# Projections by Strassen's seven block products in place of eight, q and k of all rows first and v after them

**Trace summary.** How to read it: one execution, slowest core, us unless ns; L and a number is a source line. 1 busy time by engine, 2 the same in 40 slices (tenths; PEclk the granted TensorE clock), 3 DMA queues, 4 the chain that set the end, 5 groups by cost and what they waited for, 6 DMA issues and landing times.

```text
span 3059.8 us, 61633 instructions
## 1 busy us (share of the span) xinstructions
PE 3018.5 (99%) x24578; PEld 2403.3 (79%) x24578; DVE 1827.1 (60%) x2694; ACT 1366.4 (45%) x2840; POOL 804.2 (26%) x523
## 2 busy tenths in 40 slices
PE   8999999999999899999999999999999999999998
PEld 5899988888888677777777777777788888878887
DVE  4489972211222788888888888888566433433332
ACT  2266652222221677777777777777222211111111
POOL 1011112000000344444444444446454101111110
PEclk9999999999999999999999999999999999999999
DMA  5643314333333343333333333332673000010100
GB/s 180 230 177 115 115 65 151 106 106 108 105 104 117 107 110 84 85 94 88 91 102 88 84 86 90 91 95 81 208 263 127 28 20 16 28 35 28 35 14 14
DMA packets 198177, 296.28 MB, mean 97 GB/s; under 512 B 28008, under 2 KB 105992, under 8 KB 196136
## 3 DMA queue, kind: packets, MB, share of 16 engines
q1 hardware_dynamic: 189060, 286.34, 30.0%
q0 software_dynamic: 576, 6.29, 0.6%
q10 hardware_dynamic: 8292, 0.05, 0.2%
HBM read 189.13 MB, written 102.18 MB: 95 GB/s over the span
## 4 chain that ended last, share of the span: by engine, by line
PE 64%; DMA 1%; DVE 1%; ACT 0%; issue 0%; POOL 0%; SPq 0%; DVEq 0%; POOLq 0%; ACTq 0%
PE b_po L1499 16%; PE b_ps L1470 12%; PE d_pf L1973 12%; PE d_po L1984 11%; PE b_tp_act L1482 7%; PE c_po L1746 4%; PE b_tp_dve L1482 3%; DMA c_ot<-o_t 1%; PE d_pt L1965 0%; DVE c_ol L1762 0%; DVE o_first_rest L1762 0%; ACT b_p L1438 0%; ACT c_oh L1707 0%; POOL d_y L1914 0%; DVE norm_st L983 0%
## 5 line engine op out<-in xcount | busy, mean ns | idle before, releaser
L1529 DVE TENSOR_REDUCE b_nm<-b_ps 128x1 f32<-128x1024 f32 x512 | 602.1, 1217 | 17.6 <-PE b_ps L1470 4.5
L1438 ACT ACTIVATE b_p<-b_ps,b_nm 128x1024 f32<-128x1024 f32 x512 | 564.6, 1112 | 29.2 <-DVE b_nm L1529 29.2
L1499 PE MATMUL b_po<-b_pt,b_v 128*64 128x256 f32 x4096 | 498.3, 385 | 0.8 <-DVE b_pt L1549 0.8
L1443 ACT ACTIVATE b_pt<-b_tp_act 128x512 f32<-128x512 f32 x512 | 307.9, 601 | 305.4 <-PE b_tp_dve L1482 305.4
L1549 DVE COPY b_pt<-b_tp_dve 128x512 f32<-128x512 f32 x512 | 351.5, 687 | 117.0 <-PE b_tp_dve L1482 116.9
L1482 PEld LDWEIGHTS b_tp_act<-ident,b_p 64*128 64x128 f32 x4096 | 311.5, 138 | 118.2 <-issue 100.6
L1499 PEld LDWEIGHTS b_po<-b_pt,b_v 128*64 128x64 f32 x4096 | 272.0, 136 | 128.5 <-ACT b_pt L1443 0.9
L1482 PE MATMUL b_tp_act<-ident,b_p 64*128 64x64 f32 x4096 | 347.6, 225 | 2.4 <-issue 2.4
L1482 PE MATMUL b_tp_dve<-ident,b_p 64*128 64x64 f32 x4096 | 348.0, 225 | 0.0
L1948 ACT ACTIVATE d_ge<-d_pf,b_t 128x512 f32<-128x512 f32 x128 | 88.2, 689 | 579.9 <-PE d_pf L1973 579.9
L1482 PEld LDWEIGHTS b_tp_dve<-ident,b_p 64*128 64x128 f32 x4096 | 311.8, 138 | 14.7
(11 more groups left out here) (302 smaller groups left out, 6115.9 us busy)
## 6 DMA issues: line engine op xcount, KB each, us to landing
b_raw_q<-q_t SPq DMA_DIRECT2D x124, 256.0 KB, 4.2
q_t<-p_qk SPq DMA_DIRECT2D x64, 256.0 KB, 2.0
k_t<-p_qk SPq DMA_DIRECT2D x64, 256.0 KB, 2.0
v_n<-p_vs SPq DMA_DIRECT2D x32, 512.0 KB, 3.2
b_v<-v_n SPq DMA_DIRECT2D x32, 512.0 KB, 3.9
b_raw_k<-k_t SPq DMA_DIRECT2D x124, 128.0 KB, 4.3
c_ot<-o_t SPq DMA_DIRECT2D x7, 2048.0 KB, 10.1
a_x<-x SPq DMA_DIRECT2D x32, 256.0 KB, 3.2
```

The costliest lines, as they stand in the source:

```text
L1438: act.activation(pr[k % 4][:], ps[k % 2][:], ACT.Exp, bias=nm[:, k % 4:k % 4 + 1], accum_out=rs[:, n:n + 1]).then_inc(exp_done, 1)
L1443: act.activation(dst, src, ACT.Copy).then_inc(t_out[0], 1)
L1499: mm = pe.matmul(po[rows, (blk % 2) * 2 * P:(blk % 2 + 1) * 2 * P], vt[u][:, kc, rows], pt[blk % 2][h][:, kc, :], start=(kc == 0), stop=(k ...
L1529: dve.tensor_reduce(nm[:, k % 4:k % 4 + 1], ps[k % 2][:], axis=AX.X, op=ALU.max, negate=True).then_inc(max_done, 1)
```

**Timings so far.**

| what | us |
|---|---|
| median of three runs | 3061.3 (3059.5 to 3061.43) |
| the profiled execution | 3061.68 |
| its span | 3059.8 |
| TensorE matmul busy | 3018.5 (99%) |
| TensorE weight load busy | 2403.3 (79%) |
| VectorE busy | 1827.1 (60%) |
| ScalarE busy | 1366.4 (45%) |
| projections, 453.0 to 1000.0 of the span | 547.0 |

**Reference program.**

```python
def _attention(x, W_qkv, W_out, b_out):
    qkv = x @ W_qkv                      # (4, 1024, 512) @ (512, 3072)
    q, k, v = jnp.split(qkv, 3, axis=-1) # 1024 columns each
    ...
    scale = DH ** (-0.5)
    attn = jnp.einsum('bqhd,bkhd->bhqk', q, k) * scale
    ...
x = _L0_cond_ref(x, ...)                 # the graph layer
x = x + g_msa * _attention(_modulate(_layernorm(x), sh_msa, sc_msa), W_qkv, W_out, b_out)
```

**Modification.** A row tile of 512 and a block of weights are cut into 2x2 blocks. From the four blocks of each operand three more are made by sums (`SUMS_W`, `SUMS_X`), all seven are split into high and rest, and seven products replace eight. In a unit of q and k (32 of them) every product is two groups of 6 matmuls with a 128x128 weight load and 256 moving columns. In a unit of v (16 of them) every product is 6 matmuls with 512 moving columns. Four results come out of each unit: ScalarE copies two PSUM states, VectorE makes the rest in five sums of a bank with an SBUF tile. The scaling of q moves to the weights. q and k of all eight tiles are made first, with the v weights over the place of the q and k weights afterwards; the high and rest blocks of the first six row tiles go to DRAM (14 x 512 floats for each of 128 partitions, 3.67 MB a tile) and come back for v. The loops over the batch are written out. The first tile's blocks and those of half of the q and k weights are made during the graph layer, the others in the projections.

```diff
+GROUPS = ((0, 2), (2, 4), (4, 6), (6, 7))
+SUMS_W = ((4, 2, 3, ALU.add), (6, 0, 2, ALU.subtract), (5, 4, 0, ALU.subtract), (2, 1, 5, ALU.subtract))
+SUMS_X = ((4, 2, 3, ALU.subtract), (3, 3, 0, ALU.subtract), (5, 2, 3, ALU.subtract), (6, 1, 5, ALU.subtract))
+def block_sum(dve, o, sums, n, sem, done):
+    out, a, b, op = sums[n]
+    if n:
+        dve.wait_ge(sem, done + n)
+    dve.tensor_tensor(flat(raw(o, out)), flat(raw(o, a)), flat(raw(o, b)), op).then_inc(sem, 1)
...
 def graph_attention(...):
+    W_HIGH = {10: (0, 0), 12: (0, 1), 13: (0, 2), 14: (0, 3), 16: (1, 0), 18: (1, 1), 19: (1, 2), 20: (1, 3)}
+    W_SUM = {9: (0, 0), 10: (0, 2), 16: (1, 0), 17: (1, 2)}
+    W_REST = {11: (0, 0), 13: (0, 1), 14: (0, 2), 15: (0, 3), 18: (1, 0), 19: (1, 1), 20: (1, 2), 21: (1, 3)}
+    X_HIGH = {25: 0, 27: 1, 28: 2, 29: 3}
+    X_SUM = {25: 0, 26: 2}
+    X_REST = {27: 0, 28: 1, 29: 2, 30: 3}
...
 def projections(...):
+    NG = B * S // 512
+    NQ = NG * PAIRS // 2
+    NV = NG * 2
+    V_TILES = (NG - 1, NG - 2) + tuple(range(NG - 2))
+    PRODUCTS = ((0, 0, p_a, True), (5, 5, p_b, True), (4, 3, p_d, True), (6, 4, p_e, True),
+                (1, 1, p_a, False), (2, 2, p_d, False), (3, 6, p_e, False))
...
 # SyncE
+            def kept_blocks(g):
+                sp.wait_ge(x_rest, 4 * g + 4)
+                o = x[g % 2]
+                for first, last, src in ((0, 7, o.high), (7, 11, o.rest_a), (11, 14, o.rest_b)):
+                    sp.dma_start(xs[g, :, first:last, :], src[:].bitcast(F32).rearrange("p s k n -> p s (k n)")).then_inc(xs_out, 16)
+            def loaded_blocks(j):
+                g = V_TILES[j]
+                sp.wait_ge(m_done, 7 * (NQ + 2 * j - 2))
+                sp.wait_ge(xs_out, 48 * (NG - 2))
+                o = x[(j + 1) % 2]
+                for first, last, dst in ((0, 7, o.high), (7, 11, o.rest_a), (11, 14, o.rest_b)):
+                    sp.dma_start(dst[:].bitcast(F32).rearrange("p s k n -> p s (k n)"), xs[g, :, first:last, :]).then_inc(xs_in[j % 2], 16)
...
 # TensorE
-                terms = [(lhs[i][c], rhs[j][c]) for i, j in ((1, 0), (0, 1), (0, 0)) for c in range(KC)]
+            def qk_product(g, p, wi, xi, out, start):
+                for i in range(2):
+                    terms = [(a[:, 0, c, i * P:(i + 1) * P], b_[:, 0, c, :])
+                             for a, b_ in ((rest(w[p], wi), high(x[g % 2], xi)), (high(w[p], wi), rest(x[g % 2], xi)),
+                                           (high(w[p], wi), high(x[g % 2], xi))) for c in range(2)]
+                    for n, (a, b_) in enumerate(terms):
+                        mm = pe.matmul(out[:, i * 256:(i + 1) * 256], a, b_, start=(start and i == 0 and n == 0), stop=(n == 5), skip_group_check=True)
+                return mm
+            def v_product(u, s, wi, xi, out, start):
+                terms = [(a[:, 0, c, s * P:(s + 1) * P], b_[:, 0, c, :])
+                         for a, b_ in ((rest(x[u], xi), high(wv, wi)), (high(x[u], xi), rest(wv, wi)),
+                                       (high(x[u], xi), high(wv, wi))) for c in range(2)]
+                for n, (a, b_) in enumerate(terms):
+                    mm = pe.matmul(out[:], a, b_, start=(start and n == 0), stop=(n == 5), skip_group_check=True)
+                return mm
+            for v in range(NQ + NV):
+                g, p = divmod(v, PAIRS // 2)
+                j, s = divmod(v - NQ, 2)
+                if v < NQ:
+                    if p == 0:
+                        pe.wait_ge(x_rest, 4 * g + 4)
+                    if g == 0:
+                        pe.wait_ge(w_rest, 4 * p + 4)
+                elif j >= 2 and s == 0:
+                    pe.wait_ge(xs_in[j % 2], 48 * (j // 2))
+                for step, (wi, xi, out, start) in enumerate(PRODUCTS):
+                    bank_free(v, step)
...
 # VectorE
+            for v in range(NQ + NV):
+                u = v % 2
+                total = total_qk if v < NQ else total_v
...
+                dve.tensor_tensor(total[:], p_b[:], slots[u][2][:], ALU.add).then_inc(sums, 1)
+                beside(v, 0)
...
+                dve.tensor_tensor(slots[u][1][:], p_d[:], total[:], ALU.add).then_inc(sums, 1)
+                beside(v, 1)
...
+                dve.tensor_tensor(slots[u][3][:], p_e[:], slots[u][1][:], ALU.add).then_inc(sums, 1)
+                beside(v, 2)
...
+                dve.tensor_tensor(slots[u][1][:], p_d[:], total[:], ALU.add).then_inc(sums, 1)
+                beside(v, 3)
...
+                dve.tensor_tensor(slots[u][2][:], p_e[:], total[:], ALU.add).then_inc(sums, 1)
+                beside(v, 4)
```

More of the change, by code:

```diff
@@ L991, in norm_statistics, with projections @@
     dve.tensor_scalar(var_eps[:], mean_var[:, :, 1], EPS, None, ALU.add).then_inc(var_ready, 1)
[L994 to L1002, removed]
+def projections(nc, block, chain, t, ident, mod_t, y, q_t, k_t, v_n, xs, pair0, place, base_operands, norm, graph):
+    NG = B * S // 512
+    NQ = NG * PAIRS // 2
+    NV = NG * 2
+    V_TILES = (NG - 1, NG - 2) + tuple(range(NG - 2))
+    V_ORDER = (0, 4, 5, 6, 1, 2, 3)
+    PAIR_AT = NQ + 8
+    Y0_AT, OUT_AT, Z_AT, W3_AT, TOTAL_AT = 34816, 8192, 30720, 43008, 57344
+    st, mv, ve, half, rstd = norm
     with ExitStack() as ctx:
@@ L1023, in projections @@
         pt = banks(ctx, nc, "p_pt", 2)
[L1024 to L1032, removed]
+        p_a, p_b, p_d, p_e = pm
+        PRODUCTS = ((0, 0, p_a, True), (5, 5, p_b, True), (4, 3, p_d, True), (6, 4, p_e, True),
+                    (1, 1, p_a, False), (2, 2, p_d, False), (3, 6, p_e, False))
+        m_done, copies, sums, stats_done, var_ready, rstd_ready, w3_in, wv_in, xs_out, pair_in, pair_rounded = sems(
+            chain, nc, "proj", "m_done copies sums stats_done var_ready rstd_ready w3_in wv_in xs_out pair_in pair_rounded")
+        y_in = [graph.y1_in, sems(chain, nc, "proj", "y_in")[0]]
+        xs_in = sems(chain, nc, "proj", "xs_in0 xs_in1")
+        out_done = [sems(chain, nc, "proj", " ".join("out%d%d" % (u, n) for n in range(4))) for u in range(2)]
+        z_done, t_done, xm_done = graph.z_done, graph.zt_done, graph.xm_done
+        w_sums, w_high, w_rest = graph.w_sums, graph.w_high, graph.w_rest
+        x_sums, x_high, x_rest = graph.xb_sums, graph.xb_high, graph.xb_rest
         def rows_stored(engine):
@@ L1059, in load_pair0 @@
+            def loaded_blocks(j):
[5 more added lines that the diff above has]
+                    sp.dma_start(dst[:].bitcast(F32).rearrange("p s k n -> p s (k n)"), xs[g, :, first:last, :]).then_inc(xs_in[j % 2], 16)
             def load_pair0():
+                for n in range(4):
+                    sp.wait_ge(out_done[0][n], 16 * 3)
@@ L1060, in load_pair0 @@
                 for h in range(2):
-                    for half in range(2):
-                        rows = slice(half * D1, (half + 1) * D1)
+                    for hf in range(2):
+                        rows = slice(hf * D1, (hf + 1) * D1)
                         sp.dma_start(raw_q[h][rows, :], q_t[0, h * D1:(h + 1) * D1, :]).then_inc(pair_in, 16)
-                        sp.dma_start(raw_k[h][rows, :], k_t[0, h * D1:(h + 1) * D1, half * S // 2:(half + 1) * S // 2]
-                                     ).then_inc(pair_in, 16)
@@ L1067, in turn @@
[L1067 to L1083, removed]
-                        sp.dma_start(v_n[bass.ds(b * PAIRS, PAIRS), row:row + P, :].rearrange("a p d -> p a d"),
-                                     vs[n % 2][:].rearrange("p (a d) -> p a d", d=P)).then_inc(v_out[n % 2], 16)
-                        if n:
-                            freed(v_out, 2, g * GT, n - 1, v_free)
-                    freed(v_out, 2, g * GT, GT - 1, v_free)
-                    if not last:
-                        load_y(b + 1, hf)
@@ new lines, in _ @@
+            load_w(sp, t, w[3], 3, w3_in)
+            load_y(2)
+            for v in range(NQ + NV):
+                g, p = divmod(v, PAIRS // 2)
+                if v < NQ and p == 0 and g < NG - 2:
+                    kept_blocks(g)
+                if v < NQ and p == 2 and g + 3 < NG:
+                    sp.wait_ge(z_done, GT * (g + 2))
+                    load_y(g + 3)
+                if v == NQ - 2:
+                    sp.wait_ge(m_done, 7 * (NQ - 2))
+                    cols = t["w_qkv"].rearrange("(k p) n -> p k n", p=P)[:, :, 2 * INNER:]
+                    for ab in range(2):
+                        sp.dma_start(wv.raw_a[:, 2 * ab:2 * ab + 2].rearrange("p s k n -> p (s k) n"),
+                                     cols[:, :, ab * 512:(ab + 1) * 512]).then_inc(wv_in, 16)
+                if v >= NQ and (v - NQ) % 2 == 0 and 2 <= (v - NQ) // 2 + 1 < NG:
+                    loaded_blocks((v - NQ) // 2 + 1)
+                if v == PAIR_AT:
+                    load_pair0()
+                sp.wait_ge(sums, 5 * v + 3)
+                store(v, 3)
+                sp.wait_ge(copies, 2 * v + 2)
+                store(v, 0)
```

(236 more changed lines are left out.)

365 lines of the change are left out of this document (198 added, 167 removed).

**Estimate beforehand.** TensorE was taken to bound the projections, by number of matmuls times distance between starts. 3061 us less 48 for fewer matmuls plus 10 for waits and graph layer gave 3023, stated as 3021 us, range 3002 to 3050.

**After the run.** The kernel now needs 1.7% less time.

The changed kernel takes 3008.1 us (median of 4 runs, 3005.8 to 3010.9), the kernel before 3060.7 us. The ratio is 0.9828, with a 95% interval of 0.9816 to 0.984: 52.6 us less. The profiled spans, 3009.1 and 3059.8 us, differ by 50.7 us.

A forecast was written before the change was run, and what follows sets the result against it.

The forecast's parts named there:

- The price of a 256 column matmul: In the q and k products, 256 columns take about 0.12 us between starts, 2688 such matmuls making 323 us.
- The rival: In q and k, 128x128 loads bind matmuls at about 0.14 us: 376 us, no stage gain, about 3070 us; slower 0.09.
- The 48 us of fewer matmuls: In the projections, products fall from 524 us (2304 at 0.2275) to 476 us, taking 48 us off the path.
- The waits of 6 us and 2 us: In the projections, 6 us where last q/k weights are made and v weights replace them; 2 us for v tile traffic.
- The mean load: In the projections, VectorE's five sums take 3.5 us in a unit of 10 us, staying below TensorE's load.
- The DMA: In a 19 us v tile, 3.67 MB loads and 1 MB stores need 14 us at about 330 GB/s: just fits.
- The graph layer's 1 or 2 us: Ahead of the projections, the graph layer gets more VectorE work, costing 1 or 2 us.

**Why the prediction was right in its sum and off in several of its terms.**

The forecast was 3021 us within 3002 to 3050; 3008.1 us were measured, a gain of 52.6 us where about 40 were expected.

**The main cause** is the number of products. TensorE was busy 542 of the 547 us of the projections, and seven block products in place of eight took 52.2 us off that stage (546.9 to 494.6 us). With the eighth product put back into the changed kernel it took 3072.2 us, 64.1 us more, and the stage grew by the same 64.1 us.

**The price of a 256 column matmul** was estimated as 0.12 us, from 512 and 320 columns, both 14 ns above 2.4 columns per ns. It measured 0.120 us. The kernel before with its q and k products cut into groups of 256 columns, nothing else, took 3074.4 us, 13.1 us more. So Strassen's saving is not an eighth of the stage: some 64 us of products go, and 12 or 13 us come back as shorter matmuls.

**The rival**, a matmul bound by its 128x128 load at 0.14 us, did not come true: loads start every 0.120 us. But the load may well be what sets the 0.120 us. A 128x128 load with only 80 columns took 0.119 us in the kernel before, at full clock, as much as the 256 columns take by their number, and no run tells the two apart.

**The 48 us of fewer matmuls** (524 us for the products before, 476 after) were sized too low. TensorE's busy time in the stage fell by 52.7 us (542.2 to 489.5). The term that was off is the price of a 512 column matmul, taken as 0.2275 us from the first tile alone. Taking the time from the first product to the last one's end, 542.2 us, less about 10 us of transposes (112 of them, 0.36 us for four), 532 us / 2304 = 0.231 us is the mean over all tiles; in the last tile four start every 0.93 us:

```profile
990.41 1.10 PE L1161 MATMUL p_pm<-p_wv_rest,p_xh 128*128 128x512 f32 x4
991.34 1.10 PE L1161 MATMUL p_pm<-p_wvh,p_xh 128*128 128x512 f32 x4
```

This is the kernel before, on TensorE's timeline; the first tile, which reads other buffers, had 0.91 us. On the side after, the 476 us were near: 489.5 us less 10 us of transposes and 1.7 us lost to the low clock at the stage's start are 478 us. So at full clock the products fell by some 54 us.

**The waits of 6 us and 2 us** allowed for the weights and the row tiles measured 0.9 us together. The mean load was judged rightly (VectorE 268 of 495 us), but its crowding was taken for waits. Three of the four banks have two or three products' time to be emptied and the fourth has six, and the extra work on VectorE fitted in there.

**The DMA** was judged to need 14 of a v tile's 19 us, at about 330 GB/s. The rate was right, the bytes were not: a v tile stores 2.1 MB and not 1 MB, so that 5.8 MB need 17.5 us at that rate. Five of the six tiles with loads moved 300 to 317 GB/s at a busy share of 0.89 to 0.97, the sixth 358 GB/s at 1.07. That the traffic still "just fits", as forecast, was in part luck: the overlooked stores took most of the room that the estimate had left. With the six tiles neither stored nor loaded, the kernel took 3009.9 us, no different. By the Trainium skill, "DMA: Bandwidth & Descriptors", section "Specifications", the HBM limit of one core is about 358 GB/s. The trace does not show it as a ceiling: the tile with a mean of 358 GB/s had up to 459 GB/s in slices of half a microsecond (889 to 909 us, changed kernel):

```profile
GB/s 188 200 245 337 343 345 344 347 345 344 345 347 348 381 406 411 434 401 258 459 459 430 459 311 393 442 410 426 414 373 356 332 308 322 344 346 349 344 344 345
```

**The graph layer's 1 or 2 us** measured 4.4: the first product starts at 457.5 us in place of 453.0. Of that, 0.4 us stood before the layer's first exponential, 2.7 us come up to its last one, and 1.3 us behind it. The last part is TensorE's clock. Its granted clock from 457 to 462 us, first before, then after (stretch, length, busy us of PE, PEld, DVE, ACT and POOL, granted clock, DMA share, GB/s):

```profile
457.00:462.00 5.00, 5.00 (x23) 4.13 (x22) 0.00 (x0) 1.49 (x3) 0.14 (x2) 1.00 0.65 218
```

```profile
457.00:462.00 5.00, 5.00 (x25) 4.93 (x26) 1.22 (x2) 2.13 (x3) 2.30 (x2) 0.57 0.53 187
```

In front of it TensorE had idled 1.5 and 1.0 us, in the kernel before 0.6 and 1.0. It is tempting to take the longer gap for the cause, but the kernel before with its q and k products in groups of 256 columns idled 0.6 and 1.0 us too, and its clock fell all the same:

```profile
451.00:455.00 4.00, 4.00 (x24) 4.00 (x23) 0.00 (x0) 0.10 (x1) 1.41 (x3) 0.57 0.18 66
```

So what made the clock fall stays open. Of the 2.7 us the traces show a part. They are a net figure: up to the ninth exponential the changed kernel was 1.2 us faster (in the kernel before, ScalarE waited 4.2 us there for rows from the DMA), and from the ninth on, where the first of the extra sums and copies are made, it was 3.9 us slower. In that part TensorE idled 2.2 us in all, and this wait, which the kernel before has not, is most of it (us in total, times, longest):

```profile
PE a_px L866 <- ACT x_first_raw L810: 1.8, 2, 1.2
```

TensorE waits there until ScalarE has modulated rows of the first tile out of a PSUM bank. What delays ScalarE was not isolated. Moving VectorE's preparation to GpSimd left the start at 457.4 us, and moving ScalarE's copies there made it 463.2 us, with new waits; neither run takes the extra work away altogether.

**The rest of the program** was taken as unchanged. From the first attention product to the end the profile has 2059.9 us before and 2057.0 after, in the attention none of it (1151.5 and 1151.7 us up to the output projection). The kernel before with shorter matmuls had 2058.6, the one with the eighth product put back 2054.7. The kernel before, and the one with shorter matmuls, show one gap of 2.3 us on TensorE within the MLP, marked "issue"; the changed kernel and the one with the eighth product do not. That is most of the 2.9 us; what makes the gap was not tried.

**Added up**, the profiled span fell by 52.2 us in the projections and by 2.9 us behind them, and 4.4 us came back ahead of them: 50.7 us. The forecast's total of about 40 us was too small mainly by two terms, the products (some 6 us) and the waits (7 us); the graph layer, dearer than thought, took 2 or 3 us of that back and the low clock 1.7 us.

**What to carry to other kernels.**

Where one engine is busy 99% of a stage at full clock, price its instruction by the distance between starts, by shape and over all the stage's tiles, and multiply; even with the first tile's price alone that gave the fall in TensorE's busy time within 5 us (48 for 52.7), while allowances for crowding elsewhere were mostly not used. A cheaper algorithm in blocks pays for shorter instructions (12 or 13 us of some 64 here), so price that by itself before writing it. Extra traffic and extra sums cost next to nothing in this stage, with VectorE busy for 268 of 495 us and TensorE waiting 0.9 us; the DMA stood at a share of 0.94 in v, so what else shortens v may meet it (argued, not run). Count the bytes of such traffic tile by tile: here half of the stores were overlooked.

**What the runs showed of the hardware.**

- A 128x128 load with every 256 columns takes 0.120 us between starts, with PEld busy 334.7 of 336.0 us. With 80 columns behind the same load it is 0.119 us, so the load and the 256 columns cost nearly the same, and either may be the limit. At the low clock the first products of q and k came 0.21 us apart.
- The distance of two 512 column matmuls is not one number: 0.2275 us in the first tile, 0.2334 us in the last one, in the same kernel and at a granted clock of 1.00. The buffers alone do not explain it: with the q and k products in groups of 256 columns, the last tile's v products, which read the same buffers, started 0.229 us apart.
- TensorE's granted clock fell towards the 1.2 GHz level (0.57 over 5 us) behind two gaps of 1.5 and 1.0 us. Behind gaps of 0.6 and 1.0 us it stayed at 1.00 in the kernel before and fell to 0.57 over 4 us in the kernel before with 256 columns. In the changed kernel the twelve matmuls behind the gaps took 3.02 us in place of 1.69, and the first 3.6 us of the projections ran at the low clock, together some 3 us lost.
- A VectorE sum of a PSUM bank and an SBUF tile, 512 float32 columns, took 0.69 us, as much as the plain copy of the bank.
